# A fused attention and FFN kernel: second transposes and FFN one quarter forward

## The diff under test

The second transposes move from quarter 16 to quarter 15 of a group, and every FFN step (`T_G`, `T_H`, `T_Y`, `T_LIF`, `T_FIN`) by one quarter too. The second layer norm (`T_DEV2`, `T_NORM2`) stays. The low part of the attention (`att_lo`) moves on VectorE from the start of quarter `T_OT + 1` to the end of quarter `T_OT`, behind `prob_lo`. `FILL`, the number of score tiles that alternate between two banks, goes from 24 to 22.

```diff
-    T_DEV2, T_NORM2, T_XT2 = 13, 14, 16
-    T_G = [18, 20, 22, 24]
-    T_H = [21, 23, 25, 27]
-    T_Y, T_LIF, T_FIN = 27, [29, 30, 31, 32, 33], 34
+    T_DEV2, T_NORM2, T_XT2 = 13, 14, 15
+    T_G = [17, 19, 21, 23]
+    T_H = [20, 22, 24, 26]
+    T_Y, T_LIF, T_FIN = 26, [28, 29, 30, 31, 32], 33
...
-    FILL = T_G[0] - T_S1 - 2
+    FILL = (T_G[0] - T_S1) // 2 * 2 - 2
...
                     nc.vector.tensor_tensor(X[:, n, :], p_mm[:, 0:D], X[:, n, :], ALU.add).then_inc(x1_done, 1)
-                n = batch_at(u, T_OT + 1)
-                if n is not None:
-                    dve.wait_ge(ot_hi, n + 1)
-                    nc.vector.tensor_tensor(att_lo[:, :, :], p_t[:, 0:D].rearrange("p (c s) -> p c s", c=C),
-                                            att_hi[:, :, :].bitcast(F32), ALU.subtract).then_inc(ot_lo, 1)
                 g = lead_at(u, T_V + 1, LEAD_V)
...
                                             ALU.subtract).then_inc(plo_done, 1)
+                n = batch_at(u, T_OT)
+                if n is not None:
+                    dve.wait_ge(ot_hi, n + 1)
+                    nc.vector.tensor_tensor(att_lo[:, :, :], p_t[:, 0:D].rearrange("p (c s) -> p c s", c=C),
+                                            att_hi[:, :, :].bitcast(F32), ALU.subtract).then_inc(ot_lo, 1)
                 n = batch_at(u, T_OP + 1)
```

## What the kernel has to compute

```python
def block(x, ctx):
    a = layernorm(x)
    Q, K, V = proj(a, w_q, b_q), proj(ctx, w_k, b_k), proj(ctx, w_v, b_v)
    att = softmax(Q @ K.T / sqrt(16)) @ V              # per head
    x = x + att @ w_o.T + b_o
    y = square(relu(layernorm(x) @ W_fc.T)) @ W_proj.T
    mem, count = 0, 0
    for _ in range(5):                                 # spikes
        mem = 0.9 * mem + y - (mem > 1.0)
        count += mem > 1.0
    return x + count / 5
```

## Where the time went without the edit

| | before |
|---|---|
| median of 2 runs | 262.82 us (261.5 to 264.14) |
| the profiled execution | 262.97 us, span 261.2 us |
| PE busy | 236.9 us, 91% |
| DVE busy | 190.3 us, 73% |
| ACT busy | 149.9 us, 57% |
| POOL busy | 132.9 us, 51% |
| chain that ended last | PE 68%, DVE 17% |

### One profiled run, no edit

The page is one execution under the profiler, slowest core; times in us unless marked ns, Lnnn a source line. Parts: engine busy times, 40 slices in busy tenths (PEclk is TensorE's granted clock), DMA queues, the critical chain, the costliest instruction groups (busy, mean ns, idle before and its releaser), DMA issues.

```text
span 261.2 us, 6284 instructions
## 1 busy us (share of the span) xinstructions
PE 236.9 (91%) x2388; PEld 220.6 (84%) x2388; DVE 190.3 (73%) x369; ACT 149.9 (57%) x294; POOL 132.9 (51%) x222
## 2 busy tenths in 40 slices
PE   6789899879777999999999999999799899999990
PEld 6689789878677999999999999899698799999980
DVE  5597779979946765779785979597869848653516
ACT  3664658438637666775667575656456455435430
POOL 6416596596784568356945395538435515020000
PEclk9999999999979999999999999999999999999997
DMA  6699338414412330233033312321100010010111
GB/s 204 194 308 244 90 84 224 112 35 143 116 30 75 90 102 24 78 87 101 25 109 96 93 33 65 97 78 53 43 2 4 2 43 0 3 41 0 44 40 40
DMA packets 22410, 21.24 MB, mean 81 GB/s; under 512 B 3046, under 2 KB 22118, under 8 KB 22374
## 3 DMA queue, kind: packets, MB, share of 16 engines
q1 hardware_dynamic: 22329, 20.82, 28.3%
q10 hardware_dynamic: 51, 0.01, 0.0%
HBM read 7.47 MB, written 2.10 MB: 37 GB/s over the span
## 4 chain that ended last, share of the span: by engine, by line
PE 68%; DVE 17%; issue 3%; ACT 3%; DMA 3%; SPq 3%; POOL 1%; POOLq 0%; DVEq 0%; ACTq 0%
PE p_y L941 18%; PE p_mm L830 5%; PE p_g L830 5%; PE p_g L831 5%; PE p_g L832 5%; PE p_mm L831 5%; PE p_mm L832 5%; PE p_s L873 4%; PE p_st L902 4%; DVE row_max L716 2%; PE p_t L839 2%; SPq L348 2%; DVE qk_rest L758 2%; PE p_o L1052 2%; DMA Q<-parts 2%
## 5 line engine op out<-in xcount | busy, mean ns | idle before, releaser
L941 PE MATMUL p_y<-w_proj_raw,h_act 128*128 128x256 f32 x240 | 58.8, 384 | 0.0
L423 POOL TENSOR_TENSOR prob<-prob 128x512 f16<-128x512 f32 x32 | 36.9, 1154 | 40.3 <-ACT prob L503 40.3
L716 DVE TENSOR_REDUCE row_max<-p_s 128x4 f32<-128x512 f32 x52 | 35.5, 684 | 30.0 <-PE p_s L873 27.9
L941 PEld LDWEIGHTS p_y<-w_proj_raw,h_act 128*128 128x128 f32 x240 | 43.2, 190 | 4.6
L503 ACT ACTIVATE prob<-p_st 128x512 f32<-128x512 f32 x64 | 38.1, 596 | 13.3 <-PE p_st L902 9.5
L830 PE MATMUL p_g<-x_hi,w_fc_hi 128*128 128x256 f32 x128 | 39.3, 307 | 0.0
L831 PE MATMUL p_g<-x_lo,w_fc_hi 128*128 128x256 f32 x128 | 36.1, 282 | 0.0
L832 PE MATMUL p_g<-x_hi,w_fc_lo 128*128 128x256 f32 x128 | 36.1, 282 | 0.0
L543 ACT ACTIVATE h_act<-p_g 128x512 f32<-128x512 f32 x32 | 19.0, 595 | 29.1 <-PE p_g L832 29.1
L787 DVE TENSOR_TENSOR prob<-prob 128x512 f16<-128x512 f32 x32 | 27.8, 870 | 0.0
L830 PEld LDWEIGHTS p_g<-x_hi,w_fc_hi 128*128 128x128 f32 x128 | 24.3, 190 | 0.3
(11 more groups left out here) (132 smaller groups left out, 623.3 us busy)
## 6 DMA issues: line engine op xcount, KB each, us to landing
K<-parts SPq DMA_DIRECT2D x42, 128.0 KB, 2.4
Q<-parts SPq DMA_DIRECT2D x42, 128.0 KB, 2.4
ctx_raw<-ctx_t SPq DMA_DIRECT2D x8, 256.0 KB, 2.7
out<-X SPq DMA_DIRECT2D x7, 256.0 KB, 2.1
X<-x SPq DMA_DIRECT2D x1, 1024.0 KB, 8.5
w_fc_raw<-wfc_t SPq DMA_DIRECT2D x1, 1024.0 KB, 10.3
w_proj_raw<-wproj_t SPq DMA_DIRECT2D x1, 1024.0 KB, 8.1
X<-x SPq DMA_DIRECT2D x2, 256.0 KB, 3.6
```

Of the source, the lines that this page charges most:

```text
L423: nc.gpsimd.tensor_tensor(prob_lo[:, i % PB, :], prob[:, i % PB, :], prob_hi[:, i % PB, :], ALU.subtract).then_inc(plo_pool_done, 1)
L716: nc.vector.tensor_reduce(row_max[:, n % 3, HQ * q:HQ * (q + 1)], scores(i), AX.X, ALU.max).then_inc(max_done, 1)
L941: return nc.tensor.matmul(y_bank(g, k), h_act[:, buf, j, S * k:S * (k + 1)], W_raw["proj"][:, 2 * i + j, :], start=2 * i + j == 0 and (k = ...
```

## Timing with the edit

Change in run time: +1.8%.

| | before | after |
|---|---|---|
| median | 262.75 us (261.44 to 264.14) | 267.59 us (266.18 to 268.99) |
| after / before | | 1.0181, 95% interval 1.015 to 1.0211 |
| span of the profiled execution | 261.2 us | 266.0 us |

The kernel became slower by 1.8%; the interval reaches just past 2%. The medians are of all runs, the ratios leave out single runs that took over 1.5% longer than the fastest of their kernel. These lines of the page after give the span, the busy time of the engines and the chain that ended last.

The account below looks back on a forecast made before the run. The prediction took TensorE to bound the kernel and summed 262.8 + 7.7 (stalls) - 1.1 (first stall free) - 1.3 (waits already there) - 1.0 (gain) = 267.1 us, 1.6% more. It predicted 267 us, between 262.3 and 270.5.

Parts of the forecast that it names:

- What bounds the kernel: Whole kernel: TensorE bounds it, busy 19.87 of 20 us from 130 to 150 us and 18.66 from 190 to 210 us.
- The stall, 7 x 1.1 = 7.7 us: Quarters 15, 23, ..., groups 0 to 6: TensorE waits for att_hi, then att_lo, about 1.1 us each, 7.7 us in all.
- Taken off for the first stall (1.1) and for waits already there (1.3): First stall, in the unfilled stretch, may cost nothing (-1.1 us); later ones replace waits already there (-1.3 us).
- The gain, 1.0 us: Ahead of the FFN: one quarter's idle time and filler matmuls are won, about 1 us.
- The strongest: Unfilled stretch: scores wait for row_max, two or three new stalls cost clock, about 3 us together, 270 us; over 2% slower, 0.32.
- The other, some 262 us: At the shared bank: VectorE and ScalarE pass it on while TensorE would wait anyway; nothing lost, kernel ends near 262 us.

## Review

### Why the prediction was right, and where three of its terms were off

The prediction said 267 us, 1.6% more than before, because TensorE would stall seven times for 1.1 us; measured were 267.59 us. The main cause is the one it gave. The change puts the second transposes directly behind the attention's transposes, into the same PSUM bank, so TensorE must wait until ScalarE and VectorE have read the bank. With only the bank of the second transposes exchanged, all else of the change kept, the kernel took 259.19 instead of 267.59 us (1.2% below the kernel before instead of 1.8% above), and the seven waits, 7.5 us, were gone.

**What bounds the kernel.** It was said that TensorE does, so that a stall there lengthens the kernel. It holds: in the middle of the run a group took 1.5 us longer with the change, 1.34 us of idle TensorE in it instead of 0.14.

**The stall, 7 x 1.1 = 7.7 us.** Right in place, number and size: seven waits of 1.02 to 1.29 us, 7.5 us.

**Taken off for the first stall (1.1) and for waits already there (1.3).** The first of the seven stalls was to cost nothing, and later ones were to replace other waits. This step failed. Between the first Relu of the first group and that of the last, six of the waits lie. The change takes 167.50 us for it (78.89 to 246.39), the run with the bank exchanged 161.36 (76.05 to 237.41); the lines are ScalarE's Relu, after and with the bank exchanged:

```profile
78.89 0.60 ACT L543 ACTIVATE h_act<-p_g 128x512 f32<-128x512 f32 x1 [0.88 <-PE p_g L832]
...
246.39 0.60 ACT L543 ACTIVATE h_act<-p_g 128x512 f32<-128x512 f32 x1 [2.04 <-PE p_g L832]
```

```profile
76.05 0.60 ACT L543 ACTIVATE h_act<-p_g 128x512 f32<-128x512 f32 x1 [0.89 <-PE p_g L832]
...
237.41 0.60 ACT L543 ACTIVATE h_act<-p_g 128x512 f32<-128x512 f32 x1 [2.04 <-PE p_g L832]
```

The difference is 6.14 us, 1.02 for each wait: nothing was absorbed. Of the seven stretches between those Relus, the six that hold a wait were 0.91 to 1.15 us longer than with the bank exchanged; the last, which holds none, was as long (14.72 and 14.73 us). The wait that a stall might have replaced, 1.14 us for `att` at 209.07 in the kernel before, is gone with the change, but with the bank exchanged too. The whole stretch follows the waits in the other kernels as well:

| the second transposes | sum of the six waits | first Relu of the first group to that of the last |
|---|---|---|
| a quarter later (before) | 0 | 161.40 us |
| moved, in a bank of their own | 0 | 161.36 us |
| moved, at the end of their quarter | 3.9 us | 165.32 us |
| moved (the change) | 6.2 us | 167.50 us |
| as the change, a spare VectorE pass in seven quarters without them | 6.3 us | 167.21 us |
| as the change, a spare VectorE pass ahead of `att_lo` in their quarters | 8.3 us | 169.21 us |

Nor was the first stall free: it lasted 1.29 us. Windows from 72 to 76 us (PE, PE's loads, DVE, ACT, POOL, the granted clock), after and with the bank exchanged:

```profile
72.00:74.00 2.00, 1.51 (x11) 1.48 (x12) 0.94 (x2) 0.80 (x2) 1.83 (x4) 0.61 0.34 100
74.00:76.00 2.00, 2.00 (x23) 2.00 (x22) 1.02 (x2) 1.04 (x3) 1.66 (x7) 0.54 0.00 0
```

```profile
72.00:74.00 2.00, 1.50 (x21) 1.46 (x22) 1.48 (x3) 0.80 (x2) 1.79 (x5) 1.00 0.00 0
74.00:76.00 2.00, 2.00 (x29) 1.96 (x27) 1.27 (x4) 0.60 (x1) 1.87 (x3) 1.00 0.03 8
```

The granted clock was 0.61 and 0.54 with the change and 1.00 with the bank exchanged. 2 x (1 - 0.61) + 2 x (1 - 0.54) = 1.7 us of full clock were lost. The runs agree with that size: of the kernel with the change, the three with a mean clock of 0.995 or 0.996 took 266.18 to 266.42 us, where the median of all is 267.59.

**The gain, 1.0 us.** Right in sign, mis-sized: it was counted as one quarter's idle time and filler, and the traces show 2.9 us. With the bank exchanged the kernel took 259.19 against 263.02 us before, and 261.02 with `att_lo` also back in its old place on VectorE. In the kernel before, the FFN's first Relu and that of the last group stand at:

```profile
80.20 0.60 ACT L543 ACTIVATE h_act<-p_g 128x512 f32<-128x512 f32 x1 [0.89 <-PE p_g L832]
...
241.60 0.60 ACT L543 ACTIVATE h_act<-p_g 128x512 f32<-128x512 f32 x1 [1.99 <-PE p_g L832]
```

With the bank exchanged, the first Relu comes at 76.05 instead of 80.20, and from there on both take the same time (161.36 and 161.40 us). Of these 4.15 us, 1.3 are a difference of the start: that run is as far ahead in a score tile which comes before anything that the change moves (before, then with the bank exchanged).

```profile
47.69 0.39 PE L873 MATMUL p_s<-K,Q 96*128 96x128 bf16 x4
```

```profile
46.39 0.39 PE L873 MATMUL p_s<-K,Q 96*128 96x128 bf16 x4
```

The remaining 2.9 us are the gain. A part not counted is the clock: the profile before has the low level behind its own wait of 1.92 us for the Q rows, which a DMA brings, near 72 us (same columns), 2 x (0.17 + 0.50 + 0.18) = 1.7 us of full clock.

```profile
72.00:74.00 2.00, 0.70 (x5) 0.71 (x6) 0.00 (x0) 0.67 (x2) 1.83 (x5) 0.83 0.26 72
74.00:76.00 2.00, 2.00 (x11) 1.94 (x11) 1.12 (x2) 0.00 (x0) 1.75 (x5) 0.50 0.00 0
76.00:78.00 2.00, 2.00 (x41) 2.00 (x39) 1.19 (x2) 1.19 (x2) 1.29 (x2) 0.82 0.03 8
```

With the bank exchanged, the second transposes are done before that wait (70.13 instead of 75.08), the wait is 0.90 us, and the clock stays. Less this clock the gain would be some 1.2 us (an estimate, 2.9 - 1.7), near the forecast. Three runs of the kernel before with a mean clock of 0.993 took 261.05 to 261.49 us, some 1.5 us under its median; but three with 0.987 to 0.989 took 261.42 to 261.50 us, so the clock is not all in which its runs differ.

**What the sum owes to luck.** Up to the first Relu, the forecast had a gain of 1.0 us and a free first stall. The first stall, with the clock behind it, spent 1.7 of the 2.9 us again (from that score tile, at 47.56 with the change, to the first Relu 31.33 us instead of 29.66 with the bank exchanged), so that the first Relu came 1.3 us sooner than before. Behind it, the forecast had 6.6 us of stalls less 1.3; measured were 6.1. The two errors ahead of the first Relu nearly cancelled: the mechanism and the size of the stall were understood, but that the total came within 0.5 us is in part luck.

**The other outcomes.** The strongest was over 2% slower, 270 us: the scores, back on a single PSUM bank two quarters sooner, wait for `row_max` in the stretch before the FFN, and new stalls cost clock. Of the second half the first stall did so, the other six not: the granted clock is 1.00 from 76 to 256 us, and the kernel before lost as much (1.7 us) near 72 us. The first half came to little: a wait of 0.92 us for `row_max` does stand at 70.58 with the change, but the kernel before with the score bank given up sooner, and `att_lo` moved, has such a wait too and had its first Relu only 0.15 us later. Those two parts together did take 264.64 us there, most of it at another place: a wait for `row_max` that grew from 1.47 to 1.92 us, with a clock of 0.50 behind it. The other, some 262 us because the bank is passed on while TensorE would wait anyway, fails on the seven waits.

Open is why, with the bank exchanged, three groups in the middle are 0.5 to 0.6 us longer than before and the two behind them 0.6 and 0.8 us shorter.

### What to carry to other kernels

When a step moves in a schedule, look which buffer it writes and who had it last in its new place: on an engine that takes its instructions in order, a write directly behind another write to the same bank must wait here until that one has been read in full, 1.02 us a time. Moving it behind 0.4 us of other work took away 0.4 us of the wait; giving it a bank that was free anyway took away all, and turned 1.8% slower into 1.2% faster. Count repeated stalls in full on an engine that is busy 99% of the time, and compare stretches that hold the same work. Look at the granted clock behind each gap before and after: here a wait of 1.92 us that became 0.90 us also gave back 1.7 us of clock.

### What the runs showed of the hardware that was not expected

The clock behind a gap does not follow the single gap's length alone. A wait of 1.92 us was followed by the clock's lower level twice, near 73 us in the kernel before and at 188 us in the kernel before with `att_lo` moved and the score bank given up sooner; a wait of 1.47 us at 186.56 was not, nor one of 2.05 us that ended at 30.30 in the changed kernel with a spare VectorE pass in quarters without second transposes (granted clock 1.00 from 28 to 32 us). Near 72 us a wait of 1.29 us was followed by it, with another of 0.92 us shortly ahead, while with the bank exchanged two waits of 0.92 and 0.90 us in the same stretch were not, and with `att_lo` back besides not even 0.90 and 1.33 us. The six single waits of 1.02 to 1.14 us in the filled stretch left it at 1.00. The Trainium skill's TensorE: Matmul & The Clock Gate gives, in Part 1, on the clock gate, two levels, 2.4 and 1.2 GHz, set by how busy TensorE was; the windows at 1.00 and 0.50 agree with the levels.
